# Last steps of attention, the norms ahead of the first list, and the waits of the dense pairs behind the lists, in a new order

### What does this kernel compute?

```python
x = x + xattn(layernorm(x), ctx, ctx, mask)   # 16 heads, 64 keys, projections with biases
# feed-forward over the 2048 tokens xf = layernorm(x):
xa = xf @ P_w.T                               # 64 address columns
C1, C2, C3 = (top-3 softmax of xa @ U.T, spread over 12 experts, for U in (U1, U2, U3))
h = gelu(sum_e C1[:, e] * (xf @ W1[e].T))     # 12 experts of 256 x 256
y = sum_e C2[:, e] * (h @ W2[e].T) + C3 @ b2
x = x + y
```

### Which lines change?

In the last three steps of attention (t = 14, 15, 16) the copies, normalisations, low halves, weight splits, partial sums and dense pairs are issued in another order on each engine. The normalisations, transposes and splits of tiles 13 to 15 that stood in the first list's loop move ahead of it, except the last transposed copy. On GpSimd the sends of tiles 6 and 7 come a step later, and one small preparation for the second list comes behind the first send of it. The first dense slot behind each list no longer waits for all of the list's outputs, but each pair for the last use of its own bank. Ahead of the second list, VectorE's low half of its first block comes before the last sum of slot 8. In the slots that also transpose h, that transpose comes after four pairs, not three.

```diff
--- before.py
+++ after.py
@@ -684,6 +684,7 @@
                     send_x(4)
                 if t == 14:
                     send_x(5)
+                if t == 15:
                     send_x(6)
                     send_x(7)
 
@@ -726,8 +727,9 @@
                 if g == 20:
                     for n in range(HS - 1):
                         place_h(n)
-            place_h(HS - 1)
             for n in range(S):
+                if n == 1:
+                    place_h(HS - 1)
                 if n >= 2 and n + 2 < S:
                     place_h(n + 2)
                 send_h(n)
@@ -882,10 +884,10 @@
                 nc.scalar.activation(w_h[:, n, :, :], stage[:, n % RING, :, :], ACT.Copy).then_inc(w_hi, 1)
 
             for t in range(1, T + 1):
+                if t in (14, 15):
+                    copy_xf(t - 3)
                 if t < T:
                     copy_pt(t)
-                if t == 14:
-                    copy_xf(11)
                 a_high(t - 1)
                 if 4 <= t <= 13:
                     copy_z(t - 4)
@@ -893,11 +895,10 @@
                     copy_z(10)
                     copy_z(11)
                 if t == 15:
-                    copy_xf(12)
                     copy_z(12)
                     first_pair(0)
                 if t == 16:
-                    first_pair(1)
+                    copy_xf(13)
                 if 3 <= t <= 13:
                     copy_xf(t - 3)
                 if t + 2 < T:
@@ -910,7 +911,7 @@
                     exponentials(2)
                 if t + 1 < T:
                     exp_scores(t + 1)
-                if 2 <= t < 16:
+                if t >= 2:
                     normalise2(t - 2)
                 if 2 <= t < EARLY + 2:
                     split_weights(t - 2)
@@ -918,6 +919,11 @@
                     split_weights(EARLY + t - 14)
                 if t + 3 < T:
                     copy_xt(t + 3)
+            first_pair(1)
+            copy_xf(14)
+            normalise2(T - 1)
+            split_weights(CHUNKS - 1)
+
             def block_high(g):
                 act.wait_ge(block_t, g + 1)
                 if g >= HT:
@@ -982,14 +988,12 @@
                 if j + 2 < BLOCKS[0]:
                     block_high(j + 2)
                 block_copy(j)
-                if j in (2, 5, 8):
-                    copy_xf(13 + j // 3)
-                if j in (2, 5):
-                    normalise2(14 + j // 3)
-                if j in (4, 7, 10):
-                    copy_z(12 + j // 3)
-                if j == 1:
-                    split_weights(CHUNKS - 1)
+                if j == 2:
+                    copy_z(13)
+                if j == 3:
+                    copy_xf(T - 1)
+                if j in (5, 7):
+                    copy_z((j + 23) // 2)
                 if j == 22:
                     act.wait_ge(late, LATE_LESS)
                     nc.scalar.activation(late_w[:, :, :], late_w[:, :, :], ACT.Exp).then_inc(late_e, 1)
@@ -1381,7 +1385,10 @@
                     index_top(1)
                 if t == 14:
                     index_top(2)
-                a_low(t - 1)
+                if t < T:
+                    a_low(t - 1)
+                if t in (14, 15):
+                    xd_low(t - 3)
                 if t == 9:
                     early_rows(0)
                 if t == 13:
@@ -1416,25 +1423,28 @@
                     early_choice(1)
                 if t == 13:
                     find_top(2)
-                if t == 14:
-                    table_places(0)
-                    early_spread(2)
                 if t + 4 < T:
                     if t + 4 == TPB:
                         dve.wait_ge(x_in[3], 16)
                     stats1(t + 4)
                 stats2(t - 1)
                 if t == 14:
-                    xd_low(11)
+                    table_places(0)
+                    early_spread(2)
                     split_low(EARLY)
                 if t == 15:
-                    xd_low(12)
-                    sum_pairs(0, range(1, 4))
+                    sum_pairs(0, range(1, 2))
+                    a_low(T - 1)
+                    sum_pairs(0, range(2, 3))
+                if t == 16:
+                    sum_pairs(0, range(3, PAIRS))
                     split_low(EARLY + 1)
-                if t == 16:
-                    sum_pairs(0, range(4, PAIRS))
+                    xd_low(13)
                     split_low(EARLY + 2)
-            sum_pairs(1, range(1, PAIRS))
+            sum_pairs(1, range(1, 3))
+            xd_low(14)
+            split_low(CHUNKS - 1)
+            sum_pairs(1, range(3, PAIRS))
 
 
             def block_low(g):
@@ -1570,10 +1580,8 @@
                 block_low(j)
                 if j in (0, 1, 3, 4, 12, 13, 15, 16, 20, 21):
                     late_find((0, 1, 3, 4, 12, 13, 15, 16, 20, 21).index(j))
-                if j == 2:
-                    split_low(CHUNKS - 1)
-                if j in (3, 6, 9):
-                    xd_low(12 + j // 3)
+                if j == 4:
+                    xd_low(T - 1)
                 if j in (5, 7, 8, 10, 11, 14):
                     rank_route((5, 7, 8, 10, 11, 14).index(j))
                 if j == 17:
@@ -1619,10 +1627,14 @@
             sum_pairs(7, range(3, PAIRS))
             sum_pairs(8, range(1, 3))
             h_low(15)
-            sum_pairs(8, range(3, PAIRS))
+            for pair in range(3, PAIRS):
+                sum_pair(8, pair)
+            block_low(FIRST[1])
+            last_sum(8)
 
             for j in range(BLOCKS[1]):
-                block_low(FIRST[1] + j)
+                if j > 0:
+                    block_low(FIRST[1] + j)
                 if j < 7:
                     bias_route(j)
                 if j - 1 in C3_SPLIT:
@@ -1883,8 +1895,10 @@
                 if t == 14:
                     logits(10)
                     logits(11)
+                    early_pairs(0, 1)
                 if t == 15:
                     logits(12)
+                    early_pairs(2, 3)
                 if t == 9:
                     rank(0)
                 if t == 13:
@@ -1897,22 +1911,21 @@
                     transpose_xf(t - 3)
                 if t + 2 < T:
                     queries(t + 2)
-                if t == 15:
-                    early_pairs(1, 3)
+                if t == 14:
+                    early_pairs(1, 2)
                 if t < T:
                     weigh_values(t, t // TPB)
-                if t == 14:
-                    early_pairs(0, 1)
+                if t == 16:
+                    early_pairs(4, 5)
                 output_project(t - 1)
                 if t == 15:
                     early_pairs(3, 4)
-                if t == 16:
-                    early_pairs(4, 6)
                 if t + 3 < T:
                     transpose_x(t + 3)
-                if 13 <= t < 15:
-                    transpose_xf(t - 2)
-            early_pairs(6, 8)
+                if t in (13, 14, 16):
+                    transpose_xf(min(t - 2, 13))
+            early_pairs(5, 8)
+            transpose_xf(14)
 
             first_weights = [[], []]
 
@@ -1964,8 +1977,13 @@
                 layer, t = SLOTS[slot]
                 left = [whole(part[t - S1]) for part in (xd_h, xd_l)]
                 for pair in pairs:
+                    bank = BANK[pair]
                     if slot in (EARLY_SLOTS, MID):
-                        pe.wait_ge(block_out, FIRST[1 if slot < MID else 2])
+                        done = FIRST[1 if slot < MID else 2]
+                        if bank < HT:
+                            pe.wait_ge(block_lo, max(g for g in range(done) if g % HT == bank) + 1)
+                        else:
+                            pe.wait_ge(block_out, max(g for g in range(done) if Y_BANK[g % HT] == bank) + 1)
                     else:
                         pe.wait_ge(acc, SUMS * slot - SUMS + 2 * pair + 2)
                     n = layer * PAIRS + pair
@@ -2010,10 +2028,12 @@
                 if j + 2 < BLOCKS[0]:
                     transpose_block(0, j + 2)
                 multiply_block(0, j)
-                if j in (1, 4, 7):
-                    transpose_xf(13 + j // 3)
-                if j in (3, 6, 9):
-                    logits(12 + j // 3)
+                if j == 1:
+                    logits(13)
+                if j == 2:
+                    transpose_xf(T - 1)
+                if j in (4, 6):
+                    logits(12 + j // 2)
                 if j == 12:
                     rank(2)
                 if j == 15:
@@ -2029,9 +2049,9 @@
                     pe.wait_ge(w_split, EARLY)
                     pe.wait_ge(w_split_late, CHUNKS - EARLY)
                     pe.wait_ge(h_lo, 1)
-                expert_pairs(slot, range(0, 3))
+                expert_pairs(slot, range(0, 4))
                 transpose_h(S1 + slot - 1)
-                expert_pairs(slot, range(3, PAIRS))
+                expert_pairs(slot, range(4, PAIRS))
 
```

### What did one profiled run look like?

One profiled execution on the slowest core, in us unless ns is written; L12 is line 12 of the kernel. 1 busy time (PEld: TensorE's weight loads), 2 busy tenths in 40 slices (PEclk: granted clock), 3 DMA queues, 4 the chain that ended last, 5 costly groups with the idle time before them and its releaser, 6 DMA issues.

```text
span 380.4 us, 7721 instructions
## 1 busy us (share of the span) xinstructions
PE 326.9 (86%) x2071; PEld 287.2 (76%) x2071; DVE 253.9 (67%) x842; ACT 198.6 (52%) x485; POOL 236.5 (62%) x335
## 2 busy tenths in 40 slices
PE   4879989998987668598798979989998979999970
PEld 3569889987977657487788968868887979997850
DVE  3899878897877741646687825576759435553795
ACT  2477989995856604013666751333316756871000
POOL 4359578766875771100677776777724777776692
PEclk9999999998989965879899999989999998999995
DMA  7900111321311282300466736552244766740973
GB/s 221 370 14 4 57 55 57 116 83 57 99 61 44 90 294 70 106 0 15 130 190 206 246 126 223 187 186 105 103 150 130 224 195 188 216 154 1 332 271 117
DMA packets 33889, 52.21 MB, mean 137 GB/s; under 512 B 6090, under 2 KB 23860, under 8 KB 33720
## 3 DMA queue, kind: packets, MB, share of 16 engines
q1 hardware_dynamic: 26472, 35.35, 29.5%
q0 software_dynamic: 6816, 16.24, 11.9%
q10 hardware_dynamic: 560, 0.13, 0.2%
HBM read 29.75 MB, written 24.82 MB: 143 GB/s over the span
## 4 chain that ended last, share of the span: by engine, by line
PE 53%; DVE 15%; issue 10%; POOL 9%; ACT 6%; DMA 4%; DVEq 0%; SPq 0%; ACTq 0%; POOLq 0%
PE banks L1657 32%; PE banks L1940 3%; PE banks L1746 3%; PE banks L1728 3%; PE banks L1703 2%; POOL w_l L592 2%; POOL list_rows L720 2%; PE banks L1713 2%; PE banks L1716 2%; PE banks L1718 2%; DVE q_hl L1070 2%; DMA y_token<-prob,bo_sb 1%; DMA late_rows<-list_rows 1%; PE banks L1789 1%; DVE xn L1279 1%
## 5 line engine op out<-in xcount | busy, mean ns | idle before, releaser
L1657 PE MATMUL banks<-w_h,xd 128*128 128x512 f32 x288 | 96.2, 416 | 2.8 <-ACT prob L931 2.8
L1657 PE MATMUL banks<-w_h,bt 128*128 x328 | 71.0, 309 | 4.8 <-DVE bt L1442 4.8
L1657 PEld LDWEIGHTS banks<-w_h,xd 128*128 128x128 f32 x288 | 56.7, 200 | 16.5 <-issue 3.2
L1657 PE MATMUL banks<-w_l,xd 128*128 128x512 f32 x144 | 59.3, 412 | 0.0
L1657 PEld LDWEIGHTS banks<-w_h,bt 128*128 128x128 f32 x328 | 51.3, 194 | 7.6 <-issue 6.4
L694 POOL DMA_INDIRECT y_token<-prob,bo_sb x42 | 41.0, 975 | 23.4 <-DVE bo_sb L1444 13.3
L1657 PE MATMUL banks<-w_l,bt 128*128 x164 | 47.2, 288 | 0.0
L694 POOL DMA_INDIRECT y_token<-prob_t,bo_sb x40 | 39.6, 989 | 12.1 <-issue 6.0
L1279 DVE SCALAR_TENSOR_TENSOR xf_t<-banks,mask_all,xf_t 128x256 f32<-128x256 f32 x60 | 25.6, 479 | 24.0 <-ACT xf_t L841 12.2
L1442 DVE TENSOR_TENSOR bt<-banks,bt 128x256 fp32r<-128x256 f32 x82 | 33.9, 416 | 9.6 <-ACT bt L925 9.5
L925 ACT ACTIVATE bt<-banks 128x256 fp32r<-128x256 f32 x82 | 30.9, 381 | 15.3 <-PE banks L1940 14.7
(11 more groups left out here) (231 smaller groups left out, 762.7 us busy)
## 6 DMA issues: line engine op xcount, KB each, us to landing
late_rows<-list_rows SPq DMA_DIRECT2D x62, 136.0 KB, 2.8
stage<-in_w_t_dram SPq DMA_DIRECT2D x12, 512.0 KB, 3.7
list_rows<-wo_sb SPq DMA_DIRECT2D x26, 136.0 KB, 2.5
stage<-y_token SPq DMA_DIRECT2D x8, 384.0 KB
late_rows<-y_token SPq DMA_DIRECT2D x6, 384.0 KB, 3.8
mid<-y_token SPq DMA_DIRECT2D x6, 384.0 KB, 4.4
out_dram<-x_all SPq DMA_DIRECT2D x16, 128.0 KB, 2.0
wq_sb<-list_rows SPq DMA_DIRECT2D x10, 136.0 KB
```

What stands on the lines that cost most here:

```text
L1657: ins = pe.matmul(dst, a(c), b(c), start=(i == 0), stop=(i == len(terms) - 1))
```

### How fast was the old version?

| | us |
|---|---|
| time, median of 3 (lowest, highest) | 380.97 (378.94, 382.95) |
| the profiled execution | 382.12 |
| its span in the trace | 380.4 |
| TensorE busy | 326.9 (86%) |
| VectorE busy | 253.9 (67%) |
| GpSimd busy | 236.5 (62%) |
| ScalarE busy | 198.6 (52%) |
| stretch 126.3 to 176.2 (last steps of attention): TensorE busy | 38.7 of 49.9 |
| stretch 176.2 to 222.0 (first list): TensorE, GpSimd busy | 39.4, 30.2 of 45.8 |
| stretch 222.0 to 290.0 (dense slots): TensorE, GpSimd busy | 64.6, 43.2 of 68.0 |
| stretch 290.0 to 345.0 (most of the second list): TensorE, GpSimd busy | 51.8, 42.2 of 55.0 |

### What was predicted before the run?

The end of attention was taken as bound by TensorE and short waits on other engines, both list stages by GpSimd's sends. 10 us ahead of the first list plus 3 us behind it made 13 us: 368 us, range 360 to 376.

### Did it help?

| | before | after |
|---|---|---|
| time, median of 4 (lowest, highest), us | 381.84 (378.94, 382.95) | 369.38 (364.17, 369.88) |
| the profiled execution, us | 382.12 | 364.17 |
| its span in the trace, us | 380.4 | 362.4 |
| TensorE, VectorE busy, us | 326.9, 253.9 | 318.3, 253.0 |
| ScalarE, GpSimd busy, us | 198.6, 236.5 | 199.0, 235.9 |

The profiled execution after is the fastest of its kernel; the pair of traces differs by 18.0 us, and part of that is luck, as the second trace of the changed kernel shows.

A forecast was written before the change was run, and what follows sets the result against it.

The forecast's parts named there:

- Its main step: End of attention: moving both VectorE steps forward and putting dense pairs into TensorE's gaps starts the first list about 10 us earlier.
- both terms: About 10 us from an earlier start of the first list, and 3 us to the end from behind it.
- The terms ahead of the list: End of attention: 6 of 7.4 us of TensorE gaps gone, and 4 us, half of 8.2, from a higher clock.
- No work is added: End of attention: the reordering adds no work, and twelve pairs still stand ahead of the first list.
- the two waits of 7.4 us: End of attention: TensorE's 3.27 us for VectorE's transposed-tile copy and 4.15 us for the last low half; 6 counted as gone.
- Work moved out of the first list, or into it, is free: Both list stages: GpSimd's indirect sends, one every 1.28 us, set the pace, so moving work out of or into the first costs nothing.
- An earlier start passes through whole: List stages: since GpSimd's sends set the pace, the first list's start about 10 us earlier is kept in full.
- The dense pairs' waits: Behind the first list: three pairs need only banks free before 221.57; 4 to 5 us for TensorE, 3 us to the end.
- GpSimd's backlog takes it: Behind the first list: GpSimd's backlog and second-list rows still to send leave 3 of TensorE's 4 to 5 us.
- The counter-case, 382 us: Ahead of the list: packed VectorE sums and splits stop TensorE, clock stays 1.2 GHz, list starts 1-2 us later, gain behind lost.

The follow-up runs named there:

- the second trace of the changed kernel: The changed kernel run again without any edit, for a second trace beside the other runs: 369.37 us (365.59 to 372.61), ratio 0.962 to the kernel before.

### Why was the prediction right?

The forecast was 368 us, 13 us less: 10 us ahead of the first list and 3 us behind it. The medians gave 369.38 us and 12.5 us, the ratio of two comparisons 14 us. Its main step, that the new order takes away TensorE's short waits at the end of attention and the low clock around them, was right. That both terms came near their measured size is partly luck: ahead of the list a larger gain was cut by work that the forecast had taken as free, and behind it the wait that was priced gave half of its 3 us, and orders that were not priced gave the rest and more.

**Main cause.** The last three steps of attention had short waits of TensorE for steps that VectorE had late in its own program, and a low granted clock around them. With the new order of these steps alone, and nothing else of the change, the kernel took 371.7 us, a ratio of 0.976 (0.972 to 0.980), 9.2 us less than before. In the trace GpSimd's first send of a list output came 12.5 us sooner, counted from the last point ahead of the reordered steps. This is about two thirds of the whole.

**The terms ahead of the list: 6 us of idle time, 4 us of clock.** In the pair of traces the stretch from 126.5 us to the list's first product fell from 50.8 to 41.6 us: TensorE's idle time from 11.7 to 6.0 us, its busy time from 39.1 to 35.6 us. The forecast of 10 us for this stretch was 9.2.

That sum is a balance. "No work is added" overlooked the normalisations, transposes and splits that the change moves ahead of the list. With these put back inside the list and the rest of the change kept, the first product came 37.4 us after the transpose of tile 11; with them ahead it was 41.6, and in the kernel before 51.0. So the new order gave 13.6 us and the moved work took 4.2 of them. The idle time is a balance too: the two waits of 7.4 us went whole and about 2.6 us of smaller ones with them, and 4.4 us of new ones came, 1.86 us for the rows of the list's table and 2.5 us for VectorE's sums and a low half.

Of the two waits, that of 3.27 us for VectorE's copy was a matter of VectorE's order: with VectorE's two low halves put back the wait was 3.46 us again and the ratio went from 0.962 to 0.973. The other, of 4.15 us for the last low half, didn't need VectorE's new order: with VectorE's step put back it was 0.8 us and the kernel took 368.05 us, no more than the changed one, since TensorE now has a fifth dense pair to do ahead of it. The forecast had named both as VectorE's order. Whether that order would have been enough without the pair was not run.

The Trainium skill, TensorE: Matmul & The Clock Gate, section "Part 1: The HAM clock gate (the "warmup" mystery)", says that the 1.2 GHz level is the default and activity releases it. The trace agrees where the waits went: from 131.0 to 139.3 us TensorE was busy for 8.30 us and not 7.46, and the granted clock was 1.00 and not 0.59. It also has a busy stretch at the low level: from 142 to 147 us, behind a wait of 1.86 us, TensorE was busy all the time and the granted clock was 0.50.

**"Work moved out of the first list, or into it, is free."** This step failed, though the time doesn't show it. GpSimd does one send in 1.28 us, but at the first of them it had no backlog. Before, its first send came 6.6 us after the list's first product, held by a reciprocal deviation that waited for a normalisation inside the list; with the normalisations ahead of the list it was 2.3 us. That would be 4.3 us, but the same work delays the list: with it put back inside, the first product came 4.1 us sooner, the first send at 170.0 us instead of 170.4, and the kernel took 367.65 us beside 369.37. So moving the last normalisations ahead was worth nothing, by a trade of about 4 us against 4 us. Nor did the hold alone matter much: with the deviation moved behind the third send, in the kernel with the normalisations inside, the first send came 3.8 us sooner after the first product, but the 35th only 0.9 us. The deviation's own 1.4 us now stood between two sends, one send took 0.9 us longer beside a weight split of VectorE's, and about 1 us went to waits for the first blocks, which came no faster than GpSimd sent.

**"An earlier start passes through whole."** From the first send on this held: the first send came 13.5 us sooner in the trace after, and the 35th 13.2 us. With attention's new order alone, 12.5 us at the first send were 11.9 us at the second list's first product. With GpSimd held until the fourth output, its 35th send stayed 3 to 5 us late; the time of that kernel, 371.03 us, is higher by too little to be told apart.

**The dense pairs' waits: 4 to 5 us for TensorE, 3 us to the end.** Too much for these waits. Alone in the kernel before, the first pair came 2.3 us sooner and the second list 1.7 us sooner; taken out of the changed kernel, 2.9 and 1.6 us later. The forecast named as the start only the transfer that holds the last output (217.85 us); TensorE's last product of the list ran until 219.4 us, and it waited 2.19 us from there. That a part is lost on the way was right: TensorE waits longer at the first transpose of h (3.08 us against 1.81). That GpSimd's backlog takes it isn't shown, since VectorE's sums stand in the same way. The times of these two kernels, 0.992 (0.985 to 0.999) and 0.959 beside 0.962, don't resolve it.

**What was not priced.** Everything that the change does behind the first list is worth more than the forecast's 3 us: the kernel with attention's new order alone has a ratio of 0.976 (0.972 to 0.980), and the changed kernel with only the normalisations back inside the list 0.963 (0.957 to 0.968). These two differ in nothing else, and that is about 5 us, of which the waits by bank are 1.6 to 1.7 in the traces. For the rest the traces show two sources. GpSimd's small preparation ahead of the first row of h waited for the last send to land. The change puts it behind three row sends, and the gap from last send to first row falls from 3.4 to 1.3 us, which is 2.1 us of GpSimd's queue. And VectorE's low half of the second list's first block now comes before its last sum of the dense slots: TensorE's wait for it of 1.59 us is gone, with one of 0.63 us at the second block in its place. Neither was run by itself, nor was the transpose of h after four pairs, so how the remaining 3 us divide stays open.

**The counter-case, 382 us.** It needed VectorE to stop TensorE between the packed pairs. It does, but for 2.0 us in total, and the clock falls for two short stretches only (0.50 from 142 to 147 us, 0.72 from 157 to 163).

### What carries over to other kernels?

Where engines run fixed programs, look at what the waited-for engine did in the time before its step: a wait for something that only stood late costs nothing to take away, either by moving that step or by putting independent work on the waiting engine, and it is worth trying each alone. When an engine is called the pace of a stage, check its first item as well as its interval: a step left over ahead of its first item may hold it, and until it has a backlog, work among its suppliers is not free. When a forecast comes out, check its terms one by one: here the sum came out with parts that were off by up to 4 us. The remaining waits after a change name the next ones to try: moving one weight split behind the table's rows and three splits to GpSimd gave a ratio of 0.950 (0.944 to 0.956) against 0.962 (0.955 to 0.969), intervals that just touch.

### What did the runs show of the hardware that was not expected?

- Two executions of the same program differed by 5 us, and mostly TensorE's clock goes with it: in one trace of the changed kernel the granted clock was 1.00 from 20 to 40 us and 0.93 from 100 to 126, in the other 0.91 and 0.87, and by the end of the untouched part of attention the second was 3.1 us behind. Two traces have to be lined up at a point ahead of the change before they are subtracted: 18.0 us of difference between the spans stood against 12.5 us between the medians.
- A weight split of 128x1024 takes 1.22 us on VectorE and 2.39 us on GpSimd. While GpSimd's ran, a VectorE sum of 128x256 with two operands in SBUF took 1.21 us, not 0.43. The Trainium skill, SBUF — State Buffer, section "SBUF: two separate sides", describes such a lock: a VectorE operation with two SBUF inputs and a GpSimd operation that reads SBUF share a pair of ports, and whichever starts first has it for the whole instruction. The trace agrees for this pair of instructions.
- Something like it happens to GpSimd's indirect sends. In the fourteen traces twelve sends took over 1.5 us (1.75 to 2.09), and each of them began 0.06 to 0.27 us after the start of a VectorE weight split of about 1.2 us, which has two operands in SBUF. In the changed kernel the split ran from 139.37 to 140.59 us and the send from 139.43 to 141.52: it ended 0.93 us after the split, about the length of a whole send.
- Apart from these, GpSimd's indirect sends of list outputs and of rows of h took mostly 0.96 to 1.06 us with 0.30 us between them, which makes the 118 of them 150 us of a 362 us span.
